# Attention over tokens: half-height score corrections, maxima and exponentials by pairs of key tiles

**Profile.** One profiled execution on the slowest core, in us unless ns is written; L12 is line 12 of the kernel. 1 busy time (PEld: TensorE's weight loads), 2 busy tenths in 40 slices (PEclk: granted clock), 3 DMA queues, 4 the chain that ended last, 5 costly groups with the idle time before them and its releaser, 6 DMA issues. The chain is left out here.

```text
span 3519.9 us, 58394 instructions
## 1 busy us (share of the span) xinstructions
PE 3205.6 (91%) x17260; PEld 2315.6 (66%) x17260; DVE 2112.3 (60%) x5277; ACT 1719.9 (49%) x3349; POOL 257.2 (7%) x263
## 2 busy tenths in 40 slices
PE   6588858868999999999999999999999996999999
PEld 6577858744665666656666666666666655988888
DVE  4323413237666766756766766766766716777777
ACT  2233233141555555555555555555555564555555
POOL 0000000000000000000000000000000001111111
PEclk9856955875999999999999999999999995999999
DMA  1450152041000000000000000000000000000000
GB/s 71 79 73 1 45 89 37 11 134 64 3 11 9 3 12 9 3 12 9 4 11 9 3 11 9 3 12 9 3 11 9 1 1 1 3 4 4 4 4 7
DMA packets 72302, 70.52 MB, mean 20 GB/s; under 512 B 41520, under 2 KB 65712, under 8 KB 71128
## 3 DMA queue, kind: packets, MB, share of 16 engines
q1 hardware_dynamic: 69464, 57.47, 6.5%
q0 software_dynamic: 2304, 9.44, 2.0%
q10 hardware_dynamic: 288, 0.48, 0.0%
HBM read 46.56 MB, written 20.81 MB: 19 GB/s over the span
## 5 line engine op out<-in xcount | busy, mean ns | idle before, releaser
L1305 ACT ACTIVATE a_p<-a_s,a_bias_s 128x384 f32<-128x384 f32 x1728 | 950.6, 581 | 748.4 <-PE a_s L1186 446.9
L1195 PE MATMUL a_o<-a_p,a_v 128*64 128x384 f32 x3456 | 751.1, 513 | 0.5 <-ACT a_p L1305 0.5
L1172 PE MATMUL a_m<-a_k_hl,a_q_hh 128*128 128x384 f32 x1728 | 656.8, 384 | 10.4 <-DVE a_pm L1348 3.3
L1185 PE MATMUL a_s<-a_q_hh,a_k_hl 128*128 128x384 f32 x1728 | 626.4, 363 | 10.5 <-issue 10.1
L1186 PE MATMUL a_s<-a_q_lm,a_k_hl 128*128 128x384 f32 x1728 | 587.0, 340 | 0.0
L1343 DVE TENSOR_REDUCE a_pm<-a_m 128x1 f32<-128x384 f32 (+2 forms) x912 | 450.5, 504 | 176.2 <-PE a_m L1172 170.2
L1345 DVE TENSOR_REDUCE a_pm<-a_m 128x1 f32<-128x384 f32 (+3 forms) x912 | 454.4, 503 | 168.9 <-PE a_m L1172 163.7
L1172 PEld LDWEIGHTS a_m<-a_k_hl,a_q_hh 128*128 128x128 f32 x1728 | 334.9, 194 | 266.9 <-DVE a_pm L1343 105.3
L1185 PEld LDWEIGHTS a_s<-a_q_hh,a_k_hl 128*128 128x128 f32 x1728 | 327.1, 189 | 178.0 <-ACT a_p L1305 151.6
L1186 PEld LDWEIGHTS a_s<-a_q_lm,a_k_hl 128*128 128x128 f32 x1728 | 327.8, 190 | 0.0
L1195 PEld LDWEIGHTS a_o<-a_p,a_v 128*64 128x64 f32 x3456 | 171.3, 135 | 205.4 <-issue 119.2
(11 more groups left out here) (245 smaller groups left out, 4832.3 us busy)
## 6 DMA issues: line engine op xcount, KB each, us to landing
n_q<-qk_store POOLq DMA_DIRECT2D x48, 192.0 KB, 13.7
n_k<-qk_store SPq DMA_DIRECT2D x48, 192.0 KB, 13.0
v_store<-v_sb SPq DMA_DIRECT2D x6, 1152.0 KB, 5.0
a_v<-v_store SPq DMA_DIRECT2D x16, 432.0 KB, 3.8
e_wf<-w SPq DMA_DIRECT2D x3, 1536.0 KB, 10.0
t<-x SPq DMA_DIRECT2D x2, 1152.0 KB, 7.3
qk_store<-c_k_hi SPq DMA_DIRECT2D x12, 192.0 KB, 1.9
qk_store<-c_k_lo SPq DMA_DIRECT2D x12, 192.0 KB, 2.0
```

Of the source, the lines that this page charges most:

```text
L1172: pe.matmul(m_ps[:, u % 2, 0:BAND], q_hh[b][:, tile(qt)], k_hl[b][:, chunk(c)], start=True, stop=True).then_inc(s["max"], 1)
L1185: pe.matmul(s_ps[:, i % S_RING, 0:BAND], k_hl[a][:, tile(kt)], q_hh[a][:, chunk(c)], start=True, stop=False)
L1195: mm = pe.matmul(o_ps[k * HALF:(k + 1) * HALF, c % 2, 0:BAND], vh[a][:, 2 * j + k, :], probs[:, (2 * g + k) % P_RING, :], start=(j == 0), ...
L1305: act.activation(probs[:, i % P_RING, :], s_ps[:, i % S_RING, 0:BAND], ACT.Exp, bias=bias_s[a][:, col:col + 1]).then_inc(s["exp"], 1)
```

**Timings so far.**

| | before |
|---|---|
| median of 2 runs (lowest to highest) | 3518.49 us (3517.78 to 3519.2) |
| times of the two executions, beside the span of the profiled one | 3519.2 and 3517.78 us; span 3519.9 us |
| PE busy | 3205.6 us (91%) |
| DVE busy | 2112.3 us (60%) |
| ACT busy | 1719.9 us (49%) |
| POOL busy | 257.2 us (7%) |
| TensorE's granted clock, 1150 to 2920 us | 0.99 to 1.00 |

**Task.**

```python
q = shape(hidden_states @ wq)          # (B, 8, 2304, 48)
k = shape(hidden_states @ wk)
v = shape(hidden_states @ wv)
scores = jnp.einsum('bhqd,bhkd->bhqk', q, k)
scores = scores + compute_bias(rel_bias, S, S)   # depends on the distance of the tokens,
                                                 # constant beyond 27 on either side
attn = jax.nn.softmax(scores.astype(jnp.float32), axis=-1).astype(scores.dtype)
out = jnp.einsum('bhqk,bhkd->bhqd', attn, v)
out = out.transpose(0, 2, 1, 3).reshape(B, S, N_HEADS * D_KV)
return out @ wo
```

**Modification.**

- The key's low part moves between the halves of the 128 rows with the tile's parity, so that a tile's high part is in rows 0 to 63 or 64 to 127. The corrections of a pair contract 64 rows each, one on each half; the first matmuls of the scores and those of the maxima contract all 128.
- The scores of a pair have two banks together, with two such pairs (four banks); one exp takes both tiles, except where the bias beyond the near columns differs. Outputs go from two banks to one.
- The maxima are read by pairs of 384 columns, 54 units a head, from the same two banks; the near bias is added in place before the read, and the side biases after it, from a table that GpSimd prepares ahead of attention. One unit belongs to each slot.
- The maximum's row is made by DMA through memory instead of TensorE and ScalarE.
- The output matmuls take float32 operands, one matmul in place of three; the splitting of outputs and of their weights is left out.
- The value product runs two slots behind the scores instead of one.

```diff
-UNITS = KT * BANDS
-S_RING, P_RING = 3, 6
-
-K_SLOT = [4, 5, 6, 7, 8, 9]
-Q_SLOT = [10, 11, 14, 15, 16, 17]
-FIRST_MAX = 11
-LAST_TURN = 1
-WO_SLOT, QK_SLOT = 19, 26
-ROUND, OUT = 1, 3
+UNITS = SLOTS
+GROUPS = KT // (2 * CT)
+LAG, P_RING = 2, 3
+
+PROJ = [(1, 0), (1, 1), (0, 0), (1, 2), (1, 3), (0, 1), (1, 4), (1, 5), (0, 2), (0, 3), (0, 4), (0, 5)]
+PROJ_SLOT = [0, 1, 2, 4, 5, 6, 7, 8, 9, 10, 11, 13]
+FIRST_MAX = 4
+QK_SLOT = 26
+KEEP, OUT = 1, 3
+ROWS = 16 * 2
...
+def max_unit(u):
+
+    c, rest = divmod(u, CT * GROUPS)
+    group, r = divmod(rest, CT)
+    return CT * c + r, group
+
+
+def spot(kt):
+
+    group, k = divmod(kt, 2 * CT)
+    return group, k % 2, k // 2
+
+
+def projected_for(u):
+
+    qt, group = max_unit(u)
+    return 1 + max(PROJ.index((0, qt // CT)), PROJ.index((1, 2 * group)), PROJ.index((1, 2 * group + 1)))
...
-        s_ps, o_ps, m_ps, misc = psum("a_s", S_RING), psum("a_o", 2), psum("a_m", 2), psum("a_x", 1)
-        names = ("qk_in", "wo_in", "qk_hi", "qk_lo", "wo_hi", "wo_lo", "proj", "proj_hi", "proj_lo", "max", "max_read",
-                 "max_step", "max_col", "turned", "max_row", "scores", "near", "exp", "weighted", "o_hi", "o_lo", "z",
-                 "recip", "out", "added", "ready")
+        s_ps, o_ps, m_ps, misc = psum("a_s", 4), psum("a_o", 1), psum("a_m", 2), psum("a_x", 1)
...
+        def every_other(buf, half, group):
+
+            cols = buf[:, group * 2 * BAND:(group + 1) * 2 * BAND]
+            return cols.rearrange("p (t two x) -> p two t x", two=2, x=TILE)[:, half, :, :]
...
+        def unit_at(n, m, a, g):
+
+            if g < FIRST_MAX:
+                return (n, a, UNITS - FIRST_MAX + g) if weighs(n) else None
+            return (m, 1 - a, g - FIRST_MAX) if m is not None else None
+
+        def join_at(n, m, a, g):
+
+            c, j = divmod(g, PAIRS)
+            if j != FIRST_MAX:
+                return None
+            if c == 0:
+                return (n, a, BANDS - 1) if weighs(n) else None
+            return (m, 1 - a, c - 1) if m is not None else None
...
+            def max_rows(m, par, c):
+
+                sp.wait_ge(s["max_col"], BANDS * m + c + 1)
+                if c or not isinstance(m, int) or m:
+                    sp.wait_ge(s["row_in"], ROWS * BANDS * m + ROWS * c)
+                sp.dma_start(max_store[c % 2].rearrange("k p -> p k"), m_neg[:, c % 2, :],
+                             allow_slow_non_contiguous=True).then_inc(s["turned"], 16)
+                sp.wait_ge(s["turned"], 16 * BANDS * m + 16 * (c + 1))
+                row = max_store[c % 2].rearrange("k p -> (k p)").unsqueeze(0)
+                for to in (D1, HALF + D1):
+                    sp.dma_start(q_lm[par][to:to + 1, chunk(c)].bitcast(F32), row).then_inc(s["row_in"], 16)
...
             def find_max(m, b, u):
-                qt, c = divmod(u, BANDS)
-                pe.wait_ge(s["max_read"], UNITS * m + u)
-                pe.matmul(m_ps[:, u % 2, 0:BAND], q_hh[b][:, tile(qt)], k_hl[b][:, chunk(c)], start=True,
-                          stop=True).then_inc(s["max"], 1)
-
-            def turn_max(m, g):
-
-                pe.wait_ge(s["max_col"], BANDS * m + g + 1)
-                for k in range(CT):
-                    mm = pe.matmul(misc[:, 0, tile(k)], m_col[:, k, :], cst_r[:, C_ID:C_ID + P], start=True, stop=True)
-                mm.then_inc(s["turned"], 1)
-
-            def score(n, a, c, kt):
-                i = c * KT + kt
-                pe.wait_ge(s["exp"], UNITS * n + i)
-                pe.matmul(s_ps[:, i % S_RING, 0:BAND], k_hl[a][:, tile(kt)], q_hh[a][:, chunk(c)], start=True, stop=False)
-                pe.matmul(s_ps[:, i % S_RING, 0:BAND], k_hl[a][:, tile(kt)], q_lm[a][:, chunk(c)], start=False,
-                          stop=True).then_inc(s["scores"], 1)
+                qt, group = max_unit(u)
+                for k in range(2):
+                    mm = pe.matmul(m_ps[:, k, 0:BAND], q_hh[b][:, tile(qt)], every_other(k_hl[b], k, group),
+                                   start=True, stop=True)
+                mm.then_inc(s["max"], 1)
+
+            def score(n, a, g):
+                c, j = divmod(g, PAIRS)
+                at = 2 * (g % 2)
+                pe.wait_ge(s["exp"], SLOTS * n + g + 1)
+                for k in range(2):
+                    pe.matmul(s_ps[:, at + k, 0:BAND], k_hl[a][:, tile(2 * j + k)], q_hh[a][:, chunk(c)], start=True,
+                              stop=False)
+                for k in range(2):
+                    mm = pe.matmul(s_ps[:, at + k, 0:BAND], k_hl[a][rows(k), tile(2 * j + k)], q_lm[a][rows(k), chunk(c)],
+                                   start=False, stop=True)
+                mm.then_inc(s["scores"], 1)
 
             def weigh(n, a, g):
                 c, j = divmod(g, PAIRS)
-                pe.wait_ge(s["exp"], UNITS * n + 2 * g + 2 + 2)
+                pe.wait_ge(s["exp"], SLOTS * n + g + 1 + 2)
                 if j == 0:
-                    pe.wait_ge(s["o_lo"], BANDS * n + c)
+                    if c or left_over(n):
+                        pe.wait_ge(s["kept"], BANDS * n + c)
                 for k in range(2):
-                    mm = pe.matmul(o_ps[k * HALF:(k + 1) * HALF, c % 2, 0:BAND], vh[a][:, 2 * j + k, :],
-                                   probs[:, (2 * g + k) % P_RING, :], start=(j == 0), stop=(j == PAIRS - 1))
+                    mm = pe.matmul(o_ps[k * HALF:(k + 1) * HALF, 0, 0:BAND], vh[a][:, 2 * j + k, :],
+                                   probs[:, 2 * (g % P_RING) + k, :], start=(j == 0), stop=(j == PAIRS - 1))
                 mm.then_inc(s["weighted"], 1)
 
             def output(n, a, c):
 
-                pe.wait_ge(s["o_lo"], BANDS * n + c + 2)
+                pe.wait_ge(s["kept"], BANDS * n + c + 1)
                 for k in range(CT):
-                    for w, part in ((wo_hi, o_hi), (wo_lo, o_hi), (wo_hi, o_lo)):
-                        mm = pe.matmul(misc[:, 0, k * ZC:(k + 1) * ZC], part[:, tile(k)], w[a][:, :],
-                                       start=(w is wo_hi and part is o_hi), stop=(part is o_lo))
+                    mm = pe.matmul(misc[:, 0, k * ZC:(k + 1) * ZC], o_f[:, tile(k)], wo_f[a][:, :], start=True, stop=True)
...
-                        for k in range(2):
-                            score(n, a, c, 2 * j + k)
-                            maxima(units[k:k + 1])
-                    else:
-                        maxima(units[:2])
-                    if g and weighs(n):
-                        weigh(n, a, g - 1)
-                    elif g == 0 and left_over(n):
-                        weigh(n - 1, b, SLOTS - 1)
-                    maxima(units[2:])
+                            pe.wait_ge(s["row_in"], ROWS * BANDS * n + ROWS * (c + 1))
+                        score(n, a, g)
+                    unit = unit_at(n, m, a, g)
+                    if unit is not None:
+                        of, buf, u = unit
+                        need = projected_for(u)
+                        if of is m and (u == 0 or need > max(projected_for(v) for v in range(u))):
+                            pe.wait_ge(s["proj_hi"], 2 * BANDS * m + need)
+                        if u or left_over(of):
+                            pe.wait_ge(s["max_read"], UNITS * of + u)
+                        find_max(of, buf, u)
+                    if g >= LAG and weighs(n):
+                        if g == LAG:
+                            pe.wait_ge(v_in[a], 16 * (half(n) + 1))
+                        weigh(n, a, g - LAG)
+                    elif g < LAG and left_over(n):
+                        weigh(n - 1, b, SLOTS - LAG + g)
...
+            def project(m, b, i):
+                which, c = PROJ[i]
+                act.wait_ge(s["proj"], 2 * BANDS * m + i + 1)
+                if which:
+                    act.activation(k_hl[b][:, chunk(c)], misc_cols(), ACT.Identity,
+                                   bias=cst[:, C_ONE:C_ONE + 1]).then_inc(s["proj_hi"], 1)
+                else:
+                    act.activation(q_hh[b][:, chunk(c)], misc_cols(), ACT.Copy).then_inc(s["proj_hi"], 1)
+
+            def exponentials(n, a, g):
+                c, j = divmod(g, PAIRS)
+                sides = [far_side(2 * j + k, c) for k in range(2)]
+                near = [near_cols(2 * j + k, c) for k in range(2)]
+                each = ((0, 2),) if sides[0] == sides[1] else ((0, 1), (1, 2))
+                for first, last in each:
+                    if any(near[first:last]):
+                        kt = max(2 * j + k for k in range(first, last) if near[k])
+                        act.wait_ge(s["near"], len(NEAR) * n + NEAR.index((c, kt)) + 1)
+                    else:
+                        act.wait_ge(s["scores"], SLOTS * n + g + 1)
+                    col = SUN - 1 if sides[first] == 0 else 0
+                    ins = act.activation(probs[:, 2 * (g % P_RING) + first:2 * (g % P_RING) + last, :],
```

(214 more changed lines are left out.)

179 lines of the change are left out of this document (59 added, 120 removed).

**Estimate beforehand.** TensorE and the maxima's read loop were to bind in turn: 86 + 11 + 8 + 4 + 2 = 111 us a head against 129, saving 280 us over 15 to 16 heads, less 15 us: 3250 us, between 3150 and 3390.

**Effect.** The kernel now needs 4.4% more time.

| | before | after |
|---|---|---|
| median | 3518.49 us | 3675.05 us (3674.83 to 3675.27, 2 runs) |
| ratio to before, 95% interval | | 1.0444, 1.0414 to 1.0474 |
| span of the profiled execution | 3519.9 us | 3673.4 us |
| PE busy | 3205.6 us (91%) | 3292.8 us (90%) |
| DVE busy | 2112.3 us (60%) | 2030.1 us (55%) |

The kernel became 4.4% slower. VectorE and ScalarE have less to do, as intended, TensorE has fewer matmuls, and still each head takes 8 us more. The rest comes ahead of the first exponential, which is 25 us later.

A forecast was written before the change was run, and what follows sets the result against it.

The forecast's parts named there:

- Half-height corrections on different rows run side by side: Attention scores: two half-height corrections on different rows should overlap, as the value product's column halves do, sparing TensorE a full-height correction per pair.
- TensorE then needs 1.55 us a pair: Attention pairs after the change: TensorE's work falls to about 1.55 us per pair, and turning the maxima costs it nothing.
- Before, 1.7 us of the 2.39 us a pair were matmuls, 2.0 with the work spread between, and 0.4 us was waiting: Attention before: 6 x 0.17 + 0.7 = 1.7 us, about 2.0 with projections, outputs, turned maxima; remaining 0.4 waits on VectorE and ScalarE.
- The read of 768 columns costs 0.96 us, and its loop with the matmuls is level with TensorE at 1.55 us: Maxima's single buffer: matmul and read alternate, 0.51 + 0.96 + 0.07 of hand-over = 1.55 us, level with TensorE.
- Near columns add 11 us a head, projections 8, outputs 4: Per head: 22 near-column reads longer by 0.5 us, 12 projections at 0.65 us, 6 outputs and divisions at 0.65 us.
- ScalarE does not bind: Attention exponentials: ScalarE's exp for a pair stays under 2 x 0.58 us and does not bind.
- Extra tables and the first step return 15 us: Ahead of attention and in the first step, maxima alone with one buffer: these give back some 15 us of the gain.
- The way to the other side: Attention pairs: corrections run serially, TensorE idles during each whole read, about 2.5 us a pair, 3600 us; slower overall had chance 0.07.

**Why the prediction was wrong.**

The prediction was 3250 us (3150 to 3390), 8% faster; measured were 3675.05 us, 4.4% slower. The main cause is the number of times per pair of key tiles that TensorE's matmuls change their extent in the array. The extent is the number of rows contracted by the number of columns of weights: 128 by 64 in the value product, 64 by 128 in the new half-height corrections, 128 by 128 in all others. The change raised the number from two to four, each costs about 0.2 us, and the matmul that it saved was worth 0.17 us. With corrections over all 128 rows again and all else of the change kept, the kernel took 3518.05 us: 157 us less, the whole loss. With the half-height corrections kept and the maxima moved ahead of the scores, which leaves out one change of extent and no matmul, an ordinary pair fell from 2.27 to 2.06 us and the kernel took 3554.14 us.

The Trainium skill, page TensorEngine Tiling (Array Packing), section Key Properties, says that changing the tiling mode, and not just the tile, drains TensorE. The traces agree: at such a change the weights of the next block are not loaded ahead, its first matmul starts 0.27 us after the last of the block before instead of 0.18, and its second 0.28 us after the first instead of 0.18 (medians in the kernel after), together about 0.2 us. They show the lost time, not what the array does in it.

An ordinary pair of the kernel before, from its value product to the next, TensorE's lines of the timeline (start us, duration us, instruction):

```profile
1720.11 0.87 PE L1195 MATMUL a_o<-a_p,a_v 128*64 128x384 f32 x4
1720.91 0.44 PE L1185 MATMUL a_s<-a_q_hh,a_k_hl 128*128 128x384 f32 x1
1721.19 0.34 PE L1186 MATMUL a_s<-a_q_lm,a_k_hl 128*128 128x384 f32 x1
...
1721.88 0.34 PE L1172 MATMUL a_m<-a_k_hl,a_q_hh 128*128 128x384 f32 x1
1722.15 0.87 PE L1195 MATMUL a_o<-a_p,a_v 128*64 128x384 f32 x4
```

Point by point:

- *Half-height corrections on different rows run side by side.* Right. With both put on the same rows the pair took 0.17 us more and the kernel 3842.12 us, 167 us more.
- *TensorE then needs 1.55 us a pair.* This is the step that failed. The sum had five matmuls' worth of columns at 0.17 us and 0.7 us for the value product, and no term for a change of shape. The trace after has 0.80 + 0.55 + 0.37 + 0.55 = 2.27 us from the value product's start through scores, corrections and maxima: 0.62 us too little stood for the last three, at their changes of extent, and 0.10 us for the value product.
- *Before, 1.7 us of the 2.39 us a pair were matmuls, 2.0 with the work spread between, and 0.4 us was waiting.* Wrong by the same term. The matmuls of the pair above take 2.04 us, not 1.7, and the starts show why: 0.28 us after the first full-height matmul and 0.27 us before the value product, where matmuls of one shape follow each other in 0.17, and 0.80 us for the value product. Pairs with more work (a third maxima matmul, a projection, an output) take longer by that work. If each of the 862 pairs had taken what the quickest quarter of its kind takes, the heads would have been 51 of 2033 us shorter. By this estimate TensorE idled 0.06 us a pair, not 0.4: it was nearly its own limit, and there was next to no waiting for the regrouped maxima and exponentials to win back.
- *The read of 768 columns costs 0.96 us, and its loop with the matmuls is level with TensorE at 1.55 us.* The size was right (957 ns). The loop did not bind: with the read cut to 0.56 us the kernel took 3637.62 us, 37 us less, where a binding loop would have given 346, and an ordinary pair kept its 2.27 us.
- *Near columns add 11 us a head, projections 8, outputs 4.* The near columns' term did not appear: the 544 pairs without projection or output take 2.27 us on average, near columns or not, as TensorE is the slower side. Projections took more: 177 pairs have one beside them and took 3.22 us on average, 0.95 more than an ordinary pair, some 10 us a head. Outputs took 0.71 us each, 4 us a head, as forecast.
- *ScalarE does not bind.* Right: 0.90 us for two tiles, and 364.6 us of waiting in 800 us, 236.2 of them for TensorE's scores.
- *Extra tables and the first step return 15 us.* Mis-sized: the first exponential came 25 us later. 20 us went away with the shorter read. In the first step the maxima run alone at a granted clock of 0.50, and there the matmuls and the read do take turns: from 820 to 840 us TensorE did 18 matmuls in the kernel after and 33 before. The two matmuls of a loop were recorded at 1.01 us there, where the prediction had 0.51.
- *The way to the other side: corrections one after the other and TensorE idle during each read, 2.5 us a pair, 3600 us.* Neither happened. That this number is near the measured one (2.52 us a pair, 3675.05 us) is luck: the terms written for it, 0.51 + 0.96 + 0.5, add up to 1.97 and not to 2.5, and the loss had another mechanism.

What the rest of the change is worth follows from the kernel with full-height corrections: from the first to the last exponential 2012.2 us against 2036.0 before, 24 us gained over the heads, and 25 us lost ahead of them. So wider exponentials and reads, the row by DMA and single output matmuls together made no difference (ratio to before 0.9991, 0.9982 to 1.0001). Which of them won and which lost within these 24 us was not taken apart.

**What to carry to other kernels.**

Count how often per step a matmul differs in row or column extent from the one before it, and price each change (0.2 us here, as much as 450 columns at this rate of 384 in 0.17 us) beside what the smaller extent saves. If half-height matmuls are wanted, put all of the full ones together: moving two matmuls, without leaving any out, gave back 121 of 157 us. Even so count first: at 384 columns one saved matmul at best made up for one more change, not for two. Before crediting waits to other engines, read the distance between matmul starts across a change of shape as well as within a block, and see whether the sum already fills the step.

**What the runs showed of the hardware.**

- The change of extent costs the same for rows as for columns, as far as the starts show. A block of two full-height matmuls between the value product (128x64) and the corrections (64x128) took 0.55 us, of which 0.34 are the two matmuls; so did a block of two 64x128 matmuls on the same rows between two blocks of 128x128; and six full-height matmuls between two value products took 1.25 us, of which 1.02 to 1.05 are the matmuls. A change between 64x128 and 128x64 directly, in the kernel with the maxima first, was one change and no dearer: 0.37 us from the corrections' start to the value product, the same as to the maxima where those follow.
- Two half-height matmuls on different rows start 0.003 us apart (median) and together hold TensorE for 0.37 us, the change included; on the same rows they start 0.28 us apart and hold it for 0.55 us. The recorded durations say the opposite, 439 ns for one on different rows and 390 ns on the same ones: the starts tell, the durations do not.
- PE was busy 91% before and 90% after, at a 4.4% longer time. What tells of the changes in the table of groups is "issue" idle time on the weight loads: 0.25 us a pair ahead of the half-height loads, which the kernel before did not have, and about as much ahead of the value product's, in both kernels.
